# A transformer tower in pipelined steps: the next group's layer norm moved into the step in front

## The chip, the cores and the metric

The kernel runs on one core of a Trainium2 chip. The metric is the time of one execution on the device, in microseconds (us). Three executions of the kernel before took 2711.05 to 2712.44 us, with a median of 2712.24 us.

## The reference

32 sequences of 128 tokens with 256 features are embedded and pass four transformer layers, then a fifth attention with rotary positions, and on the first 16 sequences a mixture of 8 experts.

```
for l in range(4):
    h = layernorm(x, ln1_w[l], ln1_b[l])
    q, k, v = h @ wq[l], h @ wk[l], h @ wv[l]            # 16 heads of 16
    x = x + (softmax(mask(q k^T * scale)) v) @ w_proj[l] + b_proj[l]
    h2 = layernorm(x, ln2_w[l], ln2_b[l])
    x = x + relu(h2 @ w1[l] + b1[l]) @ w2[l] + b2[l]
h = x + rotary_attention(layernorm(x))
out = h + experts(layernorm(h), top_idx, combine_weights)
```

## The kernel before, in words

The 32 sequences are 8 groups of four. A step n works on three groups at once: stage A on group n (layer norm, transposition, queries and keys), stage B on group n-1 (values, and 16 units of attention: four heads of one sequence each), stage C on group n-2 (projection, residual, second layer norm, feed-forward). Steps 0 to 31 have stage A in the tower; steps 32 to 39 have it in the rotary attention; steps 40 and 41 only drain. A step has 16 slots, one unit of stage B in each. `walk` writes the steps for every engine, as loops with two steps in the body (at L275, L282, L287), so that behind every second step of a loop the engines jump back.

What stage A and stage C do in which slot stands in tables (A_TOWER and A_ROTARY at L73 to L75, C_TOWER at L77), and every engine's program is written from them in order of slots. Within a slot TensorE has this order (from L839 on): v products, then the uses of stage A, the unit's transposed scores (L756, L757), the scores of the unit two slots on (L742, L745), the products with v of the unit two slots back (L771, L772), and last the uses of stage C. ScalarE: evacuations of stage A, the four shifts of the next unit (L627), the exponential (L656), evacuations of stage C. VectorE: stage A's second halves, the maxima of the unit two slots on (L1082), the contexts of every second slot (L1087, L1090), then stage C.

All of stage A's uses share one PSUM bank, ps_a. Each is a product or a transposition on TensorE, an evacuation of the rounded half by ScalarE (v L634, t L640, q and k L646), and the remainder by VectorE (L1107, L1113, L1116), which frees the bank for the next (semaphore a_free). "t" is the transposition of the normalised group a_x (L796), "q" and "k" are six products each (L804). In the rotary attention there are also "qs" and "ks", products with swapped weight columns; VectorE multiplies with cosine and sine tables (L1124), adds (L1130), ScalarE rounds (L663) and VectorE takes the remainder one slot later (L1097). Stage C goes over two banks: ct (L815, L670, L1167), pj (L826, residual L1204), statistics in slots 4 and 5, normalisation in slot 6 (c_x, L1004), t (L831, L672, L1169), eight f1 in slots 8 to 11 (L879, L676, L1172, L1176), f2 in slots 12 to 15 (L888, residual L1204).

The layer norm of stage A takes bn_stats (L994) and bn_aggr (L998) on VectorE, the power -0.5 on GpSimd (inv_std, L504 and L506) and the normalisation on VectorE (L1004 into a_x). GpSimd also computes the low half of every unit's probabilities (pr_lo, L531), joins contexts (L512) and adds bias rows (L516).

```python
                if s == 0 and A:
                    if isinstance(n, int) and n < 2:
                        position(n)
                    stats(ln_a, n, ga)
                if s == 1 and A:
                    wait(dve, a_ready, UA - 2)
                    normalise(ln_a, n, ga)
```

When the halves of q, and later of k, are complete, SyncE writes them to memory (L391) and reads them back into the layout of the scores (L400 for q, L405 for k, eight transfers). The scores of the group's first unit (L742 in slot 14) wait for them. Steps 0, 8, 16, 24 also prepare the weights of q, k, v (`prep_a`, "prep a" steps: bias products L900 in slot 2 on TensorE, VectorE in slot 2). Steps 1, 9, 17, 25 prepare the weights of stage C ("prep c" steps: bias products in slot 11, VectorE in slots 12 and 13, L1036 and L1008).

## Time and profile before

| | us |
|---|---|
| median of three runs | 2712.24 |
| lowest, highest | 2711.05, 2712.44 |
| the profiled execution | 2708.1 |
| its span, first to last instruction | 2706.3 |
| TensorE busy | 2269.2 (84%) |
| VectorE busy | 1918.8 (71%) |
| ScalarE busy | 1677.0 (62%) |
| GpSimd busy | 1278.1 (47%) |

The span lies 1.8 us under the profiled execution's own time, and that 4.1 us under the median. TensorE's mean granted clock was 0.953 of full speed. The table averages over tower, rotary steps and experts; a change in the steps has to be read in a step.

### The profile page before, as it was taken

How to read it: one execution, taken by the hardware profiler on the slowest of the kernel's cores; microseconds unless marked ns; L12 is line 12 of the kernel's file. 1: busy time of each engine (PE TensorE's matmuls, PEld its weight loads, DVE VectorE, ACT ScalarE, POOL GpSimd, SP SyncE). 2: the span in 40 equal slices, each digit the busy share in tenths (PEclk: the TensorE clock that was granted, in tenths of full speed). 3: DMA queues.
4: the chain of work that ended last, by engine and by line, in shares of the span. 5: the costliest groups of instructions: out<-in, count | busy, mean ns of one | idle time of the engine just before them, and what ended most of it. 6: DMA issues, size and time to landing. Idle time of an engine off the chain costs nothing.

```text
span 2706.3 us, 66440 instructions
## 1 busy us (share of the span) xinstructions
PE 2269.2 (84%) x22224; PEld 1666.2 (62%) x22224; DVE 1918.8 (71%) x3691; ACT 1677.0 (62%) x4110; POOL 1278.1 (47%) x1533
## 2 busy tenths in 40 slices
PE   3788989988888999888899989888888666667996
PEld 1566667766666666666666666666655444455764
DVE  3777777777777777777777777677777666565653
ACT  0666766656666766666666656666655556567652
POOL 4454445444454444444554444445444334574443
PEclk8899999999999999999999999999999888789998
DMA  6322322223222323422222343222222234333441
GB/s 152 91 56 57 72 58 54 48 64 84 49 48 57 71 55 57 100 49 49 49 48 56 71 72 64 49 49 48 48 48 48 63 72 100 64 92 127 137 135 42
DMA packets 174596, 186.30 MB, mean 69 GB/s; under 512 B 38161, under 2 KB 146577, under 8 KB 174225
## 3 DMA queue, kind: packets, MB, share of 16 engines
q1 hardware_dynamic: 167056, 164.77, 28.1%
q0 software_dynamic: 7168, 16.92, 2.1%
q8 instruction: 192, 3.15, 0.5%
q14 instruction: 180, 1.47, 0.2%
HBM read 129.20 MB, written 52.43 MB: 67 GB/s over the span
## 4 chain that ended last, share of the span: by engine, by line
PE 51%; DVE 19%; issue 14%; DMA 6%; ACT 4%; POOL 4%; DVEq 1%; SPq 1%; ACTq 0%; POOLq 0%
PE ps_c L879 13%; PE ps_c L888 12%; PE ps_a L804 4%; DVE negm L1082 3%; PE ps_a L785 3%; DVE a_x L1004 3%; DMA out_dram<-ks,e_idx 3%; PE ps_s L742 3%; PE ps_s L745 3%; PE ps_st L757 3%; PE ps_st L756 3%; PE ps_c L826 2%; DVE x L1204 2%; DVE c_x L1004 1%; ACT shift L627 1%
## 5 line engine op out<-in xcount | busy, mean ns | idle before, releaser
L531 POOL TENSOR_TENSOR pr_lo<-pr 128x512 f16<-128x512 f32 x640 | 693.5, 1084 | 1104.2 <-ACT pr L656 1088.7
L627 ACT ACTIVATE shift<-mask_ts,negm 128x128 bf16<-128x128 bf16 x2560 | 812.2, 390 | 243.0 <-DVE negm L1082 242.2
L1082 DVE TENSOR_REDUCE negm<-ps_s 128x4 f32<-128x512 f32 x640 | 437.3, 684 | 266.2 <-PE ps_s L745 265.7
L656 ACT ACTIVATE pr<-ps_st 128x512 f32<-128x512 f32 x640 | 371.7, 581 | 106.1 <-PE ps_st L757 106.0
L756 PE MATMUL ps_st<-ident,shift 128*128 128x128 bf16 x2560 | 372.7, 226 | 75.5 <-ACT shift L627 75.5
L879 PE MATMUL ps_c<-c_xt,w1s 128*128 128x512 f16 x1728 | 402.3, 383 | 7.9 <-DVE act L1172 4.8
L757 PE MATMUL ps_st<-qs,ks 128*128 128x128 f16 x2560 | 372.7, 225 | 3.8 <-issue 3.6
L888 PE MATMUL ps_c<-w2s,hid 128*128 128x256 f16 x3072 | 356.2, 272 | 0.7 <-issue 0.3
L756 PEld LDWEIGHTS ps_st<-ident,shift 128*128 128x128 bf16 x2560 | 257.4, 101 | 124.1 <-ACT shift L627 88.4
L742 PE MATMUL ps_s<-mask_ts,ident 128*128 128x512 bf16 x640 | 255.6, 399 | 67.6 <-DMA ks<-stack_d 53.4
L888 PEld LDWEIGHTS ps_c<-w2s,hid 128*128 128x128 f16 x3072 | 290.6, 98 | 34.7 <-DVE hid L1176 0.5
L757 PEld LDWEIGHTS ps_st<-qs,ks 128*128 128x128 f16 x2560 | 259.3, 101 | 42.1 <-issue 6.2
L879 PEld LDWEIGHTS ps_c<-c_xt,w1s 128*128 128x128 f16 x1728 | 159.8, 98 | 184.3 <-issue 7.3
L745 PE MATMUL ps_s<-ks,qs 128*128 128x256 f16 x1280 | 255.9, 283 | 0.0
L1172 DVE TENSOR_SCALAR act<-ps_c,b1c 128x512 f32<-128x512 f32 x256 | 188.1, 747 | 87.3 <-ACT hid L676 87.3
L676 ACT ACTIVATE hid<-ps_c,b1c 128x512 f16<-128x512 f32 x256 | 175.7, 687 | 94.7 <-PE ps_c L879 88.3
L771 PE MATMUL ps_o<-vs,pr 128*128 128x33 f16 x2560 | 214.6, 179 | 23.1 <-DVE o_hl L1090 20.5
L804 PE MATMUL ps_a<-a_xt,wa 128*128 128x512 f16 x768 | 191.1, 386 | 43.3 <-DVE qk_hl L1116 38.5
L771 PEld LDWEIGHTS ps_o<-vs,pr 128*128 128x128 bf16 x2560 | 189.9, 98 | 40.1 <-issue 15.9
L772 PE MATMUL ps_o<-vs,pr_lo 128*128 128x33 f16 x2560 | 211.5, 178 | 0.0
L516 POOL TENSOR_TENSOR x<-x,row 128x256 f32 (+1 forms) x256 | 191.5, 748 | 0.0
L1204 DVE SCALAR_TENSOR_TENSOR x<-ps_c,x 128x512 f32 (+1 forms) x144 | 99.2, 689 | 121.9 <-PE ps_c L888 94.7
(133 smaller groups left out, 3733.3 us busy)
## 6 DMA issues: line engine op xcount, KB each, us to landing
stack_d<-qk_hl SPq DMA_DIRECT2D x80, 512.0 KB, 2.8
qs<-stack_d SPq DMA_DIRECT2D x160, 256.0 KB, 5.0
ks<-stack_d SPq DMA_DIRECT2D x320, 128.0 KB, 4.8
raw_f<-in_L_tok_w_dram SPq DMA_DIRECT2D x8, 1024.0 KB, 5.8
raw_f<-in_L_ffn_W_dram SPq DMA_DIRECT2D x8, 1024.0 KB, 5.4
pr<-in_L_ffn_W_dram SPq DMA_DIRECT2D x7, 1024.0 KB, 6.4
out_dram<-x SPq DMA_DIRECT2D x8, 512.0 KB, 6.9
tokens_d<-c_x SPq DMA_DIRECT2D x4, 512.0 KB, 6.2
```

The source lines that it names most:

```text
L531: nc.gpsimd.tensor_tensor(pr_lo[:, s % 4].rearrange("p h t -> p (h t)"), flat, hi_view(flat), ALU.subtract).then_inc(p_lo, 1)
L627: last = nc.scalar.activation(shift[:, u % 2, h, :], mask_ts[:, :], ACT.Identity, bias=negm[:, u % 4, h:h + 1])
L656: nc.scalar.activation(pr[:, s % 4], ps_st[s % 2][:], ACT.Exp, scale=SCORE).then_inc(p_exp, 1)
L742: mm(dst[:], ident16[:], mask_ts[:, :].unsqueeze(1).broadcast_to([P, 4, T]), start=True, stop=False)
L745: last = mm(dst[:, 2 * z:2 * z + 2, :], qs[:, pi, p, tok(bb)], ks[:, pi, p, :, tok(bb)], start=False, stop=z == 1)
L756: mm(dst[:, h, :], shift[:, u % 2, h, :], ident16[:], start=True, stop=False)
L757: last = mm(dst[:, h, :], ks[:, pb, p, h % 2, tok(bb)], qs[:, pb, p, tok(bb)], start=False, stop=True)
L771: mm(dst, hi_view(pr[:, u % 4, h, :]), v, start=True, stop=False)
L804: last = mm(ps_a[:, :], w, a_xt[:, kt, hx, :], start=z == 0, stop=z == len(terms) - 1)
L879: last = mm(bank[:, :], w[:, hw, kt, P * j:P * j + P], c_xt[:, kt, hx, :], start=z == 0, stop=z == len(terms) - 1)
L888: last = mm(bank[:, D * i:D * i + D], hid[:, hx, kt, T * bb:T * bb + T], w[:, hw, kt, :], start=z == 0, stop=z == len(terms) - 1)
L1082: V.tensor_reduce(negm[:, u % 4, :], ps_s[u % 2][:], AX_X, ALU.max, negate=True).then_inc(mx, 1)
```

## The change

Stage A's layer norm of group n+1 is made in step n: statistics of two sequences in slot 12 and of two in slot 13, the power on GpSimd in slot 14, the normalisation in slot 15. The layer norm of group 0 stands ahead of the first step. Each step gets the number `gn` of the group that follows. In the tower, t moves from slots 4 and 5 to 2 and 3, q from 6 and 7 to 4 and 5, k from 8 and 9 to 6 and 7. In the rotary table, t moves from 2 and 3 to 1 and 2, q and qs from 4 to 6 to 3 to 5, k and ks from 7 to 10 to 6 to 8. VectorE's part of prep a moves from slot 2 to slot 1; the position embedding of group 1 moves from step 1 to slot 0 of step 0. No operation is added to a step or left out. The changed file's line numbers are 4 to 6 higher.

```diff
-A_TOWER = [("t", 0, 4), ("t", 1, 5), ("q", 0, 6), ("q", 1, 7), ("k", 0, 8), ("k", 1, 9), ("v", 0, 0), ("v", 1, 1)]
-A_ROTARY = [("t", 0, 2), ("t", 1, 3), ("q", 0, 4), ("qs", 0, 4), ("q", 1, 5), ("qs", 1, 6),
-            ("k", 0, 7), ("ks", 0, 8), ("k", 1, 9), ("ks", 1, 10), ("v", 0, 0), ("v", 1, 1)]
+A_TOWER = [("t", 0, 2), ("t", 1, 3), ("q", 0, 4), ("q", 1, 5), ("k", 0, 6), ("k", 1, 7), ("v", 0, 0), ("v", 1, 1)]
+A_ROTARY = [("t", 0, 1), ("t", 1, 2), ("q", 0, 3), ("qs", 0, 3), ("q", 1, 4), ("qs", 1, 5),
+            ("k", 0, 6), ("ks", 0, 6), ("k", 1, 7), ("ks", 1, 8), ("v", 0, 0), ("v", 1, 1)]
...
+LN_A_SLOT = 13
...
-                if s == 0 and A:
-                    inv_std(a_mv, a_ve, a_rs, a_mvs, a_ves, a_rstd, n)
+                if s == LN_A_SLOT + 1 and gn is not None:
+                    inv_std(a_mv, a_ve, a_rs, a_mvs, a_ves, a_rstd, n + 1)
...
-                if s == 0 and A:
-                    if isinstance(n, int) and n < 2:
-                        position(n)
-                    stats(ln_a, n, ga)
+                if s == 0 and isinstance(n, int) and n == 0:
+                    position(1)
                 if s > LAG and (s - LAG) % 2 and B:
                     contexts(b, (s - LAG) // 2)
-                if s == 1 and A:
-                    wait(dve, a_ready, UA - 2)
-                    normalise(ln_a, n, ga)
-                if s == PREP_A_SLOT and prep == "a":
+                if s in (LN_A_SLOT - 1, LN_A_SLOT) and gn is not None:
+                    j = s - (LN_A_SLOT - 1)
+                    stats(ln_a, n + 1, gn, range(2 * j, 2 * j + 2))
+                if s == LN_A_SLOT + 2 and gn is not None:
+                    dve.wait_ge(a_ready, UA + 2)
+                    normalise(ln_a, n + 1, gn)
+                if s == PREP_A_SLOT - 1 and prep == "a":
                     prep_a(n, la)
```

What this does to the order of instructions is shown at three places of the tower's loop body. The first is VectorE behind slot 1's maxima, before:

```order
L1086 ISA
L1087 RECIPROCAL rec<-ps_o 128x8
L1088 ISA
L261 REGISTER_ALU
L1090 TENSOR_TENSOR o_hl<-ps_o,rec 128x256
L261 ISA
L1002 REGISTER_ALU
L1004 TENSOR_SCALAR a_x<-x,a_mv,a_rs 128x256 x4
L1081 REGISTER_ALU
L1082 TENSOR_REDUCE negm<-ps_s 128x4
L1165 ISA
L1167 TENSOR_TENSOR cxt<-ps_c,cxt 128x512
```

and with the change (L1118 is the remainder of t, L1173 that of ct):

```order
L1087 TENSOR_REDUCE negm<-ps_s 128x4
L1091 ISA
L1092 RECIPROCAL rec<-ps_o 128x8
L1093 ISA
L262 REGISTER_ALU
L1095 TENSOR_TENSOR o_hl<-ps_o,rec 128x256
L1116 ISA
L1118 TENSOR_TENSOR a_xt<-ps_a,a_xt 128x512
L1086 REGISTER_ALU
L1087 TENSOR_REDUCE negm<-ps_s 128x4
L1171 ISA
L1173 TENSOR_TENSOR cxt<-ps_c,cxt 128x512
```

The four instructions of the normalisation are gone from between the contexts and the maxima (TENSOR_REDUCE), and the first t stands there. The second place is VectorE from slot 15 to the v of the next step, before:

```order
L1081 REGISTER_ALU
L1082 TENSOR_REDUCE negm<-ps_s 128x4
L1087 RECIPROCAL rec<-ps_o 128x8
L1090 TENSOR_TENSOR o_hl<-ps_o,rec 128x256
L1204 SCALAR_TENSOR_TENSOR x<-ps_c,x 128x512
L1104 REGISTER_ALU
L1107 SCALAR_TENSOR_TENSOR vs<-ps_a,vs 128x32x16
```

and with the change:

```order
L1086 REGISTER_ALU
L1087 TENSOR_REDUCE negm<-ps_s 128x4
L1092 RECIPROCAL rec<-ps_o 128x8
L1095 TENSOR_TENSOR o_hl<-ps_o,rec 128x256
L1007 REGISTER_ALU
L1009 TENSOR_SCALAR a_x<-x,a_mv,a_rs 128x256 x4
L1210 SCALAR_TENSOR_TENSOR x<-ps_c,x 128x512
L1109 REGISTER_ALU
L1112 SCALAR_TENSOR_TENSOR vs<-ps_a,vs 128x32x16
```

The normalisation now stands behind slot 15's contexts and ahead of the residual (L1210) and of v's remainder (L1112). The third place is ScalarE in slots 2 and 3, from the shifts of slot 2 on, before:

```order
L627 ACTIVATE shift<-mask_ts,negm 128x128 x4
L261 REGISTER_ALU
L656 ACTIVATE pr<-ps_st 128x512
L667 ISA
L670 ACTIVATE cxt<-ps_c 128x512
L624 REGISTER_ALU
L627 ACTIVATE shift<-mask_ts,negm 128x128 x4
L656 ACTIVATE pr<-ps_st 128x512
L667 REGISTER_ALU
L670 ACTIVATE cxt<-ps_c 128x512
```

and with the change (L645 is the evacuation of t, L675 that of ct):

```order
L632 ACTIVATE shift<-mask_ts,negm 128x128 x4
L262 REGISTER_ALU
L661 ACTIVATE pr<-ps_st 128x512
L672 ISA
L675 ACTIVATE cxt<-ps_c 128x512
L643 REGISTER_ALU
L645 ACTIVATE a_xt<-ps_a 128x512
L629 REGISTER_ALU
L632 ACTIVATE shift<-mask_ts,negm 128x128 x4
L661 ACTIVATE pr<-ps_st 128x512
L672 REGISTER_ALU
L675 ACTIVATE cxt<-ps_c 128x512
```

The evacuation of the second t now comes between the two of ct, ahead of the shifts and the exponential.

## Rows read from the trace of the kernel before

The tower step of these rows is step 5, the rotary step is step 35, and the late stretches are slots 12 and 13 of step 9 and slots 8 to 10 of step 32.

**Rows 1.** The page: span, busy time of each engine.

```profile
span 2706.3 us, 66440 instructions
...
PE 2269.2 (84%) x22224; PEld 1666.2 (62%) x22224; DVE 1918.8 (71%) x3691; ACT 1677.0 (62%) x4110; POOL 1278.1 (47%) x1533
```

**Rows 2.** Windows: halves of a tower step, two late stretches, a rotary step.

```profile
core 0: us, PE busy (x) PEld busy (x) DVE busy (x) ACT busy (x) POOL busy (x), PEclk, DMA share, GB/s
300.70:328.70 28.00, 22.84 (x261) 17.86 (x260) 24.50 (x54) 19.82 (x52) 15.32 (x20) 1.00 0.05 20
328.70:358.70 30.00, 29.98 (x292) 21.25 (x288) 19.67 (x35) 19.79 (x49) 13.17 (x16) 1.00 0.48 90
594.60:603.70 9.10, 7.57 (x88) 6.51 (x87) 8.99 (x15) 3.52 (x10) 4.37 (x5) 1.00 0.18 45
1972.40:1989.30 16.90, 14.21 (x115) 7.76 (x113) 15.45 (x23) 10.05 (x24) 6.01 (x6) 1.00 0.32 65
2139.00:2182.00 43.00, 31.94 (x334) 23.25 (x332) 34.58 (x75) 28.85 (x79) 19.73 (x24) 0.88 0.27 75
2182.00:2192.00 10.00, 1.03 (x15) 0.61 (x12) 0.00 (x0) 1.09 (x4) 2.00 (x3) 0.63 0.75 105
```

**Rows 3.** Timeline (start us, us) of VectorE, tower step, slots 0 to 2.

```profile
304.10 1.40 DVE L994 BATCH_NORM_STATS2 a_st<-x 128x6 f32 x4
...
305.82 0.69 DVE L1107 SCALAR_TENSOR_TENSOR vs<-ps_a,vs 128x512 f16<-128x512 f32 x1
...
307.60 3.41 DVE L1004 TENSOR_SCALAR a_x<-x,a_mv,a_rs 128x256 f32 x4
...
311.53 0.68 DVE L1167 TENSOR_TENSOR cxt<-ps_c,cxt 128x512 f16<-128x512 f32 x1
```

**Rows 4.** Timeline of ScalarE, tower step, slots 2 and 3.

```profile
309.88 0.60 ACT L670 ACTIVATE cxt<-ps_c 128x512 f16<-128x512 f32 x1 [0.82 <-PE ps_c L815]
311.64 1.28 ACT L627 ACTIVATE shift<-mask_ts,negm 128x128 bf16<-128x128 bf16 x4 [1.16 <-DVE negm L1082]
...
313.30 0.58 ACT L670 ACTIVATE cxt<-ps_c 128x512 f16<-128x512 f32 x1
```

**Rows 5.** Timeline of TensorE, tower step, slots 4, 8 and 9.

```profile
311.24 0.60 PE L796 MATMUL ps_a<-cst,a_x 128*128 128x128 f32 x4
...
314.70 1.47 PE L826 MATMUL ps_c<-wp,cxt 128*128 128x256 f16 x12 [0.49 <-DVE cxt L1167]
...
328.76 2.75 PE L879 MATMUL ps_c<-c_xt,w1s 128*128 128x512 f16 x12
331.35 1.46 PE L804 MATMUL ps_a<-a_xt,wa 128*128 128x512 f16 x6
```

**Rows 6.** Timeline of VectorE, tower step, slot 5.

```profile
319.99 0.68 DVE L1204 SCALAR_TENSOR_TENSOR x<-ps_c,x 128x512 f32 x1
```

**Rows 7.** Timeline of VectorE, tower step, slots 15 and 0.

```profile
298.94 0.42 DVE L1090 TENSOR_TENSOR o_hl<-ps_o,rec 128x256 f32<-128x256 f32 x1
300.93 0.69 DVE L1204 SCALAR_TENSOR_TENSOR x<-ps_c,x 128x512 f32 x1 [1.56 <-PE ps_c L888]
302.89 0.69 DVE L1107 SCALAR_TENSOR_TENSOR vs<-ps_a,vs 128x512 f16<-128x512 f32 x1 [1.27 <-ACT vs L634]
```

**Rows 8.** Timeline of GpSimd, tower step, slot 1.

```profile
307.57 1.04 POOL L531 TENSOR_TENSOR pr_lo<-pr 128x512 f16<-128x512 f32 x1 [0.34 <-ACT pr L656]
```

**Rows 9.** Timeline of VectorE, rotary step.

```profile
2140.77 0.69 DVE L1107 SCALAR_TENSOR_TENSOR vs<-ps_a,vs 128x512 f16<-128x512 f32 x1
...
2142.77 1.80 DVE L1004 TENSOR_SCALAR a_x<-x,a_mv,a_rs 128x256 f32 x4
...
2176.44 0.83 DVE L1097 TENSOR_TENSOR qk_hl<-raw_f,qk_hl 128x512 f16<-128x512 f32 x1
```

**Rows 10.** Timeline of TensorE, rotary step, slots 2 and 14.

```profile
2144.62 1.12 PE L796 MATMUL ps_a<-cst,a_x 128*128 128x128 f32 x4 [3.79 <-DVE a_x L1004]
...
2191.73 0.60 PE L742 MATMUL ps_s<-mask_ts,ident 128*128 128x512 bf16 x1 [8.45 <-DMA ks<-stack_d]
```

More of the change, by code:

```diff
@@ L264, in walk, with after @@
     def walk(eng, step, at_layer=None, before_rotary=None):
-        step(0, 0, 0, 0, 0, 0, "t", None, None, "a")
-        step(1, 1, 1, 0, 0, 0, "t", "t", None, "c")
+        def after(g):
+            return (g + 1) % NG if isinstance(g, int) else (g + 1) & (NG - 1)
+        step(0, 0, 0, 1, 0, 0, 0, "t", None, None, "a")
+        step(1, 1, 1, 2, 0, 0, 0, "t", "t", None, "c")
         with eng.Fori(0, L - 1) as l:
@@ L275, in walk @@
             with eng.Fori(0, (NG - 2) // 2) as k:
-                step(l * NG + k * 2 + 2, 0, k * 2 + 2, k * 2, l, l, "t", "t", "t", None)
-                step(l * NG + k * 2 + 3, 1, k * 2 + 3, k * 2 + 1, l, l, "t", "t", "t", None)
-            step(l * NG + NG, 0, 0, NG - 2, l + 1, l, "t", "t", "t", "a")
-            step(l * NG + NG + 1, 1, 1, NG - 1, l + 1, l, "t", "t", "t", "c")
+                step(l * NG + k * 2 + 2, 0, k * 2 + 2, k * 2 + 3, k * 2, l, l, "t", "t", "t", None)
+                step(l * NG + k * 2 + 3, 1, k * 2 + 3, after(k * 2 + 3), k * 2 + 1, l, l, "t", "t", "t", None)
+            step(l * NG + NG, 0, 0, 1, NG - 2, l + 1, l, "t", "t", "t", "a")
+            step(l * NG + NG + 1, 1, 1, 2, NG - 1, l + 1, l, "t", "t", "t", "c")
         if before_rotary:
@@ L373, in _, with step @@
         load_layer(0)
-        def step(n, par, ga, gc, la, lc, A, B, C, prep):
+        def step(n, par, ga, gn, gc, la, lc, A, B, C, prep):
             for which in range(2):
@@ L521, in expert_rows, with step @@
                                     ).then_inc(m_x[e % 2], 16)
-        def step(n, par, ga, gc, la, lc, A, B, C, prep):
+        def step(n, par, ga, gn, gc, la, lc, A, B, C, prep):
             b, c = n - 1, n - 2
@@ L572, in step @@
                     expert_rows(s // (CAP // P), s % (CAP // P))
+        inv_std(a_mv, a_ve, a_rs, a_mvs, a_ves, a_rstd, 0)
         walk(pool, step)
@@ L617, in split_hi, with step @@
             nc.scalar.activation(e_w2s[par][:, 0], e_raw2 if raw2 is None else raw2, ACT.Copy, scale=WS).then_inc(m_h2, 1)
-        def step(n, par, ga, gc, la, lc, A, B, C, prep):
+        def step(n, par, ga, gn, gc, la, lc, A, B, C, prep):
             b, c = n - 1, n - 2
@@ L725, in _, with step @@
         mm = nc.tensor.matmul
-        def step(n, par, ga, gc, la, lc, A, B, C, prep):
+        def step(n, par, ga, gn, gc, la, lc, A, B, C, prep):
             b, c, pb = n - 1, n - 2, 1 - par
@@ L1073, in prep_r, with step @@
                 V.tensor_copy(dst[:, :, :, 1], src[:, :, :, 0]).then_inc(s_fws, 1)
-        def step(n, par, ga, gc, la, lc, A, B, C, prep):
+        def step(n, par, ga, gn, gc, la, lc, A, B, C, prep):
             b, c = n - 1, n - 2
@@ L1218, in _ @@
         V.tensor_copy(ident_h[:], cst[:, 0, :]).then_inc(s_init, 1)
+        position(0)
+        stats(ln_a, 0, 0)
+        normalise(ln_a, 0, 0)
         walk(dve, step)
```

20 lines of the change are left out of this document (10 added, 10 removed).

## The prediction

> **What bounds the kernel now.** The page comes first: TensorE is busy 84% of the span, VectorE 71% [rows 1]. Neither is full, so the bound must change with the place. The windows of one tower step show it [rows 2]: from slot 8 on TensorE works 29.98 of 30.0 us, and nothing but fewer products can shorten that half. From v's first product to the first f1 (28.0 us) it works 22.84 us, VectorE 24.50 us: there a chain of waits between three engines sets the pace, and VectorE, with 3.5 us free, is its tightest link. In a rotary step it is again a chain: TensorE is busy 31.94 of 43.0 us and then does next to nothing for 10 us [rows 2]; its wait of 8.45 us is ended by the read-back of ks [rows 10].
>
> **Tower step, second half.** k1's six products stand between the f1 of slots 8 and 9. Twelve products take 331.35 - 328.76 = 2.59 us [rows 5], so six take 1.30 us. k1 moves to slot 7, into the half where TensorE has 5.2 us free. Gain 1.3 us. The statistics that come into slots 12 and 13 cost VectorE 1.40 us plus 0.4 us for bn_aggr [rows 3] in a half where it has 10.3 us free [rows 2]; TensorE doesn't wait for it there. I cost them at nothing; if that cover is gone, at 1.8 us.
>
> **Tower step, first half.** I follow the chain of stage C, which ends in f1, since stage A's uses are in front of it in each slot.
> - v1's remainder ends at 306.51, as before. In slot 1 the normalisation held VectorE from 307.60 to 311.01 [rows 3]. Behind it stood the maxima on which ScalarE's shifts waited until 311.64 (1.16 us idle), and ct0's remainder (311.53), though ScalarE had ct0's rounded half at 309.88 + 0.60 = 310.48 [rows 3, 4]. With the normalisation gone that remainder starts at about 310.5.
> - In its place t0 and t1 come in: 0.60 us for four transpositions [rows 5], and as much on ScalarE as ct's 0.60 [rows 4]. t1 is rounded from 310.4 to 311.0, the shifts (1.28) end at 312.2, the exponential (0.6) at 312.7, and ct1's rounding starts at 312.65 where it was 313.30 [rows 4]. So 0.6 us are left of the 3.4.
> - pj0 starts at 314.2 instead of 314.70 [rows 5]: 0.5 us. Then q1 stands ahead of pj1, 1.3 us where a t of 0.5 us stood: pj1 is ready 0.3 us later than before. But its residual had waited for VectorE (319.99) [rows 6] and now starts at 319.7.
> - Slots 6 and 7 hold the same kinds of work as before, k instead of q. f1 had started at 328.76 with k0 in front [rows 5]; it starts at about 328.2, since with k0 away the last half of c_x holds it. Gain 0.5 us.
>
> Together 1.8 us a step. Lower bound 0.8: k1's 1.3 less the 0.5 that q1 and q0 could put on stage C. Upper bound 3.0: k0's and k1's 1.3 each, and 0.4 of VectorE's relief. I take 1.8, what the chain gives. Thirty steps, 2 to 31, have A and C in the tower: **-54 us** (-24 to -90).
>
> **The moved normalisation itself.** It starts behind slot 15's contexts, at 298.94 + 0.42 = 299.4 [rows 7]. It took 3.41 us in slot 1, beside GpSimd's pr_lo [rows 3, 8], and 1.80 us in the rotary step [rows 9]. With 1.80 it ends at 301.2, the residual (300.93 before) at 301.9, ahead of v0's remainder at 302.89 [rows 7]: cost nothing. With 3.41 it ends at 302.8, the residual at 303.5, and v0's remainder, and with it v1, is 0.6 us late in every step. I take 1.80, because in slot 15 GpSimd is done soon after. The Trainium skill, page "SBUF — State Buffer", section "Who interferes with whom", says that a VectorE operation that uses both port pairs, which a tensor_scalar can be, and a GpSimd operation exclude each other for a whole instruction. By that rule the duration goes with GpSimd's work at that moment, and the two rows fit it; by slot 1's row alone the sum would be 18 us smaller.
>
> **Prep steps.** In a prep c step VectorE is busy 8.99 of 9.1 us in slots 12 and 13 [rows 2]. There the statistics have no cover: what stands ahead of slot 13's contexts, 1.2 us of them, delays TensorE, four times: **+4.8 us** (0 to +9.6). Prep a takes the normalisation's place on VectorE and costs no more than before; t0 then waits for the bias products as it did.
>
> **Rotary steps 34 to 39.** The cycle is: v1, layer norm, t0, t1, q, qs, k, ks, remainder of ks1, SyncE's transfers, scores of the first unit. From v1's remainder (ends 2141.46) to that of ks1 (ends 2177.27) it takes 35.8 us [rows 9]; from there to the scores at 2191.73 [rows 10] 14.5 us, which stay. t0 started at 2144.62 behind the normalisation [rows 10]; now it can start at 2141.5: 3.1 us. t1 is no longer behind unit 2's products and ct0: 1.2 us. Against this 0.7 us, because stage C's normalisation, which stood between two remainders, falls between ks0 and k1. Net 3.6 us a step; bounds 2 (the layer norm's wait, part of it spent again on stage C) and 5.5 (two slots less as well). Six steps: **-21.6 us** (-12 to -33). The eight reads of ks and their number don't change, nor does a queue get another order.
>
> **Steps 32 and 33** have rotary A and tower C. Slots 8 to 10 take 16.9 us [rows 2]; three slots like those of the tower step's second half, (30.0 - 1.3) / 8 = 3.6 us each, would take 10.8. With ks0 and k1 gone from there, and the wait in slot 1, I take 5 us each: **-10 us** (-4 to -16). **Step 1** has stage A and B only; its layer norm goes off the chain: **-3 us** (0 to -4). **The start**: group 1's position now stands ahead of the first t, **+1.4 us** (0 to +1.4): it goes over the same four sequences as the statistics, which take 1.40 us [rows 3].
>
> **Sum:** -54 + 4.8 - 21.6 - 10 - 3 + 1.4 = -82.4 us against the profiled execution's 2708.1 gives 2625.7; the median lies 4.1 us higher, so **2630 us**. All weak ends together give -29 (2683), all strong ones -143 (2569).
>
> **The rivals.**
> - *Stage C pays for stage A* (slower). Slots 2 to 5 get two more products of 1.3 us on TensorE. If both land on the way ct, pj, residual, f1, less the 0.6 us of the shifts, f1 comes 2.0 us later; k1 gives back 1.3, and v0's delay of 0.6 is added: +1.3 a step, +39 us, with the weak ends elsewhere (+9.6 - 12 - 4 + 1.4) +34: 2746 us. It decides when f1 starts over 1.3 us later behind v than 28.0 us. For it: in slot 4 pj0 already waited for VectorE (0.49 us) [rows 5]. Against it: 5.2 us free on TensorE, and 5.2 us taken from VectorE.
> - *The normalisation in slot 15 is slow.* 3.41 us instead of 1.80: 30 x 0.6 = 18 us less gain, 2648 us. For it: the mean in the tower; against it: GpSimd idle there.
> - *k0 comes free as well.* If the splits of c_x come earlier along with stage C, a step gains 3.0 us: 36 us more, 2594 us.
> - *The change doesn't do what it says.* The orders above show that it does.
>
> **How the numbers follow.** Forecast 60%, k0 free 15%, slow normalisation 12%, stage C pays 6%, the rest (gains smaller than the weak ends, half of it within 0.2%) 7%. The range 2578 to 2680 holds the first three cases up to their outer ends. 0.2%, or 5.4 us, is about what a measurement can tell from no change. Faster 0.90, same 0.04, slower 0.06.
>
> **What would show it.** Right: no L804 between the f1 of slots 8 and 9; those slots about 3.7 us each; a tower step about 56 us; ct1's rounding, pj0 and f1 about half a microsecond earlier behind v; a_x's normalisation about 0.45 us each; rotary steps near 55 us; statistics ahead of L1036 in prep c steps. Wrong: f1 later than 28 us behind v, v's remainder waiting for the residual in slot 0, or a rotary step that keeps its length because the ks transfers land later.

## The result, and the profile after

The changed kernel takes 2624.9 us (median of four runs, 2621.4 to 2628.8) beside 2711.8 us for the kernel before in the same comparison (four runs, 2711.1 to 2712.4): a ratio of 0.9683, 95% interval 0.9667 to 0.9698. That is faster by 3.2%. The forecast was 2630 us, range 2578 to 2680. The profiled execution took 2627.2 us, against 2708.1 us before: 80.9 us less, where the sum said 82.4.

The page after, to be held against [rows 1]. The columns of the last two rows are busy us, mean ns, idle us before and what ended it.

```profile
span 2625.3 us, 66440 instructions
...
PE 2267.7 (86%) x22224; PEld 1663.7 (63%) x22224; DVE 1884.9 (72%) x3691; ACT 1669.8 (64%) x4110; POOL 1281.3 (49%) x1533
...
L884 PE MATMUL ps_c<-c_xt,w1s 128*128 128x512 f16 x1728 | 402.2, 383 | 28.2 <-DVE c_xt L1175 24.4
...
L747 PE MATMUL ps_s<-mask_ts,ident 128*128 128x512 bf16 x640 | 254.6, 398 | 44.4 <-DMA ks<-stack_d 37.5
```

TensorE's work is what it was (2267.7 us against 2269.2), so the 81 us are idle time. New is an idle time of f1: it now waits for the last half of c_x (24.4 us in all), as the prediction expected with k0 gone. VectorE lost 33.9 us of busy time though it does the same 3691 operations. The normalisation of a_x alone lost 52.1 us; other operations got longer, bn_aggr of stage A from 15.3 to 27.5 us:

```profile
L1009 DVE TENSOR_SCALAR a_x<-x,a_mv,a_rs 128x256 f32 (+1 forms) x160 | 68.0, 487 | 1.5 <-POOL a_rs L510 1.5
```

and the same row before, from the list of groups:

```profile
L1004 DVE TENSOR_SCALAR a_x<-x,a_mv,a_rs 128x256 f32 (+1 forms) x160 | 120.1, 810 | 2.3 <-POOL a_rs L506 2.0 <-issue 0.2
```

Windows of tower step 5 after, first from v's first product to f1, then the half behind it up to the next v. They answer to the first two of [rows 2].

```profile
core 0: us, PE busy (x) PEld busy (x) DVE busy (x) ACT busy (x) POOL busy (x), PEclk, DMA share, GB/s
298.60:325.80 27.20, 24.16 (x269) 18.49 (x266) 21.14 (x44) 21.09 (x56) 14.03 (x18) 1.00 0.22 54
325.80:354.50 28.70, 28.50 (x277) 20.67 (x277) 21.59 (x46) 18.29 (x45) 14.69 (x18) 1.00 0.40 62
```

TensorE has 24.16 us of work in the first stretch instead of 22.84 and 28.50 in the second instead of 29.98: k1 has crossed over. VectorE has 21.14 of 27.20 us instead of 24.50 of 28.00: what was its tightest place has 6 us free.

Timelines of step 5 after. VectorE in slots 15, 0 and 5, to be held against [rows 6, 7]:

```profile
297.13 1.52 DVE L1009 TENSOR_SCALAR a_x<-x,a_mv,a_rs 128x256 f32 x4
298.77 0.69 DVE L1210 SCALAR_TENSOR_TENSOR x<-ps_c,x 128x512 f32 x1
300.74 0.69 DVE L1112 SCALAR_TENSOR_TENSOR vs<-ps_a,vs 128x512 f16<-128x512 f32 x1 [1.27 <-ACT vs L639]
...
317.45 0.69 DVE L1210 SCALAR_TENSOR_TENSOR x<-ps_c,x 128x512 f32 x1
```

ScalarE's rounding of ct1, then TensorE: v, pj0, the f1 of slot 8 and of slot 9 [rows 4, 5]:

```profile
310.29 0.60 ACT L675 ACTIVATE cxt<-ps_c 128x512 f16<-128x512 f32 x1
```

```profile
298.57 1.47 PE L790 MATMUL ps_a<-wa,a_xt 128*128 128x256 f16 x12
...
312.04 1.47 PE L831 MATMUL ps_c<-wp,cxt 128*128 128x256 f16 x12
...
326.00 2.75 PE L884 MATMUL ps_c<-c_xt,w1s 128*128 128x512 f16 x12 [0.80 <-DVE c_xt L1175]
...
329.68 2.75 PE L884 MATMUL ps_c<-c_xt,w1s 128*128 128x512 f16 x12
```

Measured from v's first product (300.73 before), ct1's rounding comes after 11.72 us instead of 12.57, pj0 after 13.47 instead of 13.97, the second residual after 18.88 instead of 19.26, f1 after 27.43 instead of 28.03. From one f1 group to the next it is 3.68 us; before it was 4.97, with k1 between them (328.76 to 333.73).

The rotary step 35 after, VectorE and then TensorE, to be held against [rows 9, 10]. The last row is the first scores product, in slot 14.

```profile
2073.47 2.25 DVE L1009 TENSOR_SCALAR a_x<-x,a_mv,a_rs 128x256 f32 x4
...
2078.12 0.69 DVE L1112 SCALAR_TENSOR_TENSOR vs<-ps_a,vs 128x512 f16<-128x512 f32 x1 [1.20 <-ACT vs L639]
...
2109.95 0.81 DVE L1102 TENSOR_TENSOR qk_hl<-raw_f,qk_hl 128x512 f16<-128x512 f32 x1
```

```profile
2100.06 1.72 PE L809 MATMUL ps_a<-a_xt,raw_a 128*128 128x512 f16 x4 [4.09 <-DVE raw_f L1129]
...
2123.92 0.60 PE L747 MATMUL ps_s<-mask_ts,ident 128*128 128x512 bf16 x1 [3.84 <-DMA ks<-stack_d]
```

From the end of v1's remainder to the end of ks1's it takes 2110.76 - 2078.81 = 31.95 us instead of 35.8.

The whole by stretches, from the start of unit 0's exponential in one step to that in the next, worked out from every kernel's trace (a slot's interval, further down, runs from its unit's exponential to that of the slot behind):

```
us                            step 1   steps 2-31   steps 32, 33   steps 34-39
before                          54.8       1816.5     69.5 + 69.6         342.5
after                           57.6       1757.4     70.2 + 65.7         320.5
layer norm moved only           51.9       1774.1     67.6 + 64.3         318.2
tables only                     62.2       1887.4     69.9 + 68.5         344.8
after, old rotary table         57.3       1764.0     66.9 + 64.6         318.8
after, k in 8, 9                51.7       1890.5     68.1 + 65.2         315.9
  and k twice                   53.6       1813.1     70.2 + 66.0         316.5
after, normalisation twice      57.7       1766.8     68.3 + 68.2         334.2
after, statistics twice         58.4       1764.3     69.2 + 65.7         319.2
after, ks0 in slot 7            57.3       1760.2     71.2 + 68.0         318.3
after, tower one slot lower     58.5       1843.1     68.1 + 65.7         316.2
old rotary, q 5, 6, k 7, 8      55.8       1762.5     68.9 + 64.7         318.7
old rotary, step 1 old          54.3       1754.6     68.5 + 64.2         317.6
  and rotary norm ahead         54.3       1761.7     68.0 + 64.6         314.3
```

Five of these kernels have the same tower code in steps 2 to 31 (after, old rotary table, ks0 in slot 7, and the last two), and lie between 1754.6 and 1764.0 us. A difference of up to 9.4 us in that column, from one profiled execution each, says nothing.

An ordinary step (step 7 as an example) went from 57.8 to 55.9 us. The three prep a steps 8, 16, 24 became 2.6, 3.2 and 1.3 us shorter, the prep c steps 9, 17, 25 only 0.5, 0.2 and 0.1 us. Step 32 became 0.7 us longer and step 1 2.8 us longer: those two the prediction had with the wrong sign.

### The profile page after: what moved, and what is told of

Same layout as the page of the kernel before. It is cut to its first block, busy times and chain, and to the rows that moved or that the text cites. A ratio compares the mean times of both kernels' runs of the same rounds, so it can differ in the third digit from the quotient of the medians.

```text
span 2625.3 us, 66440 instructions
## 1 busy us (share of the span) xinstructions
PE 2267.7 (86%) x22224; PEld 1663.7 (63%) x22224; DVE 1884.9 (72%) x3691; ACT 1669.8 (64%) x4110; POOL 1281.3 (49%) x1533
## 4 chain that ended last, share of the span: by engine, by line
PE 55%; DVE 16%; issue 11%; DMA 6%; ACT 5%; POOL 5%; SPq 1%; DVEq 1%; POOLq 0%; ACTq 0%
PE ps_c L884 14%; PE ps_c L893 12%; PE ps_a L809 4%; PE ps_a L790 4%; PE ps_st L762 3%; DMA out_dram<-ks,e_idx 3%; PE ps_st L761 3%; PE ps_s L747 3%; PE ps_s L750 3%; DVE negm L1087 2%; PE ps_c L831 2%; DVE c_x L1009 2%; ACT shift L632 2%; DVE x L1210 1%; PE ps_c L820 1%
## 5 line engine op out<-in xcount | busy, mean ns | idle before, releaser
L884 PE MATMUL ps_c<-c_xt,w1s 128*128 128x512 f16 x1728 | 402.2, 383 | 28.2 <-DVE c_xt L1175 24.4
L893 PEld LDWEIGHTS ps_c<-w2s,hid 128*128 128x128 f16 x3072 | 290.6, 98 | 33.9
L516 POOL TENSOR_TENSOR cx<-o_hl 128x128 f32<-128x128 f32 x320 | 152.4, 476 | 67.6 <-DVE o_hl L1095 65.7
```

What stands on the lines that cost most here:

```text
L884: last = mm(bank[:, :], w[:, hw, kt, P * j:P * j + P], c_xt[:, kt, hx, :], start=z == 0, stop=z == len(terms) - 1)
L893: last = mm(bank[:, D * i:D * i + D], hid[:, hx, kt, T * bb:T * bb + T], w[:, hw, kt, :], start=z == 0, stop=z == len(terms) - 1)
```

## The experiments

All times are medians; the ratio is to the kernel before, timed in the same comparison, with its 95% interval.

**The layer norm alone.** Both tables as before, the moved layer norm as in the change.

```diff
-A_TOWER = [("t", 0, 2), ("t", 1, 3), ("q", 0, 4), ("q", 1, 5), ("k", 0, 6), ("k", 1, 7), ...
+A_TOWER = [("t", 0, 4), ("t", 1, 5), ("q", 0, 6), ("q", 1, 7), ("k", 0, 8), ("k", 1, 9), ...
-A_ROTARY = [("t", 0, 1), ("t", 1, 2), ("q", 0, 3), ("qs", 0, 3), ...
+A_ROTARY = [("t", 0, 2), ("t", 1, 3), ("q", 0, 4), ("qs", 0, 4), ...
```

> Layer norm of the next group in slots 12 to 15 as in the changed kernel, both tables as before. My theory: the two halves of a tower step pay apart. The normalisation leaves slot 1, so ct1, pj0 and f1 come earlier (0.5 to 1.2 us a step, more than in the changed kernel because no transposition comes into slots 2 and 3), but k1 stays between the f1 of slots 8 and 9, so 1.3 us are not gained: 57.9 to 57.0 us a tower step. Rotary steps gain where the normalisation stood ahead of t0 (1 to 3 us of the 3.7). Sum about -27 - 12 - 3: 2670 us (2655 to 2690). Rival, the gain is all in the tables: within 0.2% of the kernel before, 2707 us. Rival, the gain is all in the moved layer norm: 2630 us or less.

Measured: 2629.0 us, ratio 0.9705 (0.9685 to 0.9725). That is outside what I expected of my theory, on the side of the rival that gives the layer norm the whole gain. TensorE in its step 5: v, pj0, the f1 of slot 8 and of slot 9, 4.97 us apart with k1 between them.

```profile
295.21 1.47 PE L790 MATMUL ps_a<-wa,a_xt 128*128 128x256 f16 x12
...
307.88 1.47 PE L831 MATMUL ps_c<-wp,cxt 128*128 128x256 f16 x12 [0.49 <-DVE cxt L1173]
...
321.92 2.75 PE L884 MATMUL ps_c<-c_xt,w1s 128*128 128x512 f16 x12
...
326.89 2.75 PE L884 MATMUL ps_c<-c_xt,w1s 128*128 128x512 f16 x12
```

With nothing of stage A in slots 2 and 3, pj0 comes after 12.67 us and f1 after 26.71: 1.3 us earlier than before, where the change brings 0.6. k1 still stands between the f1 groups. So the half that stage C bounds can give 1.3 us a step; the tables spend 0.7 of these and fetch 1.3 from the other half, 0.6 net. Over steps 2 to 31 that is 42 us for the layer norm alone and 59 for both; the difference of 17 is above the 9 us by which equal code varies. In the other stretches the layer norm alone is as good or better: 2.9 us gained in step 1, 7.2 in steps 32 and 33, 24.3 in steps 34 to 39. In the whole time the two kernels are 4.1 us apart (2629.0 and 2624.9) with intervals that overlap: that the new tables gain anything on top of the moved layer norm is shown for the tower steps and not for the kernel.

**The tables alone.** The layer norm in slots 0 and 1 of its own step, both tables new.

```diff
-                if s == PREP_A_SLOT and prep == "a":
+                if s == PREP_A_SLOT - 1 and prep == "a":
                     prep_a(n, la)
```

> Both new tables, the layer norm in slots 0 and 1 of its own step as before (prep_a in slot 1, behind it, since t0 now stands in slot 2). My theory: k1 leaves the half in which TensorE is full (1.3 us a tower step), but t0 in slot 2 waits for the normalisation until about 311 on the scale of step 5, TensorE stands still behind that wait, and stage C is 0.5 to 1 us later: 57.9 to 57.3 us a step, sum about -18 in the tower, -6 in rotary steps: 2685 us (2665 to 2710). Rival, the tables bring the gain alone: 2640 us or less. Rival, the tables are a loss without the moved layer norm: over 2717 us.

Measured: 2789.3 us, ratio 1.0299 (1.0276 to 1.0322): slower by 3%, over the bound of the second rival and 100 us over what I expected. TensorE's t0 in step 5, and the windows of all engines (columns as above) around its wait:

```profile
328.24 0.65 PE L796 MATMUL ps_a<-cst,a_x 128*128 128x128 f32 x4 [4.13 <-DVE a_x L1004]
```

```profile
325.00:328.00 3.00, 0.00 (x0) 0.00 (x0) 2.97 (x7) 0.32 (x1) 2.37 (x4) 1.00 0.00 0
328.00:332.00 4.00, 3.76 (x31) 3.30 (x32) 1.55 (x3) 2.84 (x7) 0.68 (x1) 0.65 0.01 4
```

TensorE stands still for 4.13 us ahead of t0, and all units of stage B wait behind it; of steps 1 to 31, 28 have such a wait, of 3.3 to 4.9 us, and the three prep a steps one of 2.2 to 2.6. The kernel before has none over 1.4 us in these steps. And then TensorE works at a granted clock of 0.65. How the loss divides between the wait and the clock no run tells. The two parts of the change are not two gains that add up: on top of the moved layer norm the tables take 16.7 us off steps 2 to 31 (and give most of it back elsewhere), without it they add 80 us to the whole.

**The rotary table alone taken back.**

```diff
-A_ROTARY = [("t", 0, 1), ("t", 1, 2), ("q", 0, 3), ("qs", 0, 3), ("q", 1, 4), ("qs", 1, 5), ...
+A_ROTARY = [("t", 0, 2), ("t", 1, 3), ("q", 0, 4), ("qs", 0, 4), ("q", 1, 5), ("qs", 1, 6), ...
```

> The changed kernel with the rotary table as before. My theory: tower steps stay at 56.0 us; steps 34 to 39 lose what the lower slots bring there and keep what the moved normalisation brings: 56 to 57.5 us instead of 54.5, +1.5 to +3 us a step, and steps 32 and 33 move by less than 3 us in either direction, so +9 to +20 us: 2640 us (2634 to 2648). Rival, the rotary gain is all from the moved normalisation: 2625 us, no difference. Rival, all from the table: +22 us or more, 2648 us.

Measured: 2626.2 us, ratio 0.9697 (0.9676 to 0.9718): the first rival, no difference. In steps 34 to 39 the old table takes 318.8 us against 320.5, in steps 32 and 33 131.5 against 135.9. The rotary step's chain with the old table, v1's remainder and ks1's on VectorE, then the next scores on TensorE:

```profile
2080.44 0.69 DVE L1112 SCALAR_TENSOR_TENSOR vs<-ps_a,vs 128x512 f16<-128x512 f32 x1 [1.20 <-ACT vs L639]
...
2111.70 0.87 DVE L1102 TENSOR_TENSOR qk_hl<-raw_f,qk_hl 128x512 f16<-128x512 f32 x1
```

```profile
2127.42 0.60 PE L747 MATMUL ps_s<-mask_ts,ident 128*128 128x512 bf16 x1 [8.88 <-DMA ks<-stack_d]
```

2112.57 - 2081.13 = 31.44 us: in this step the chain is as short without the lower slots. In steps 36 and 37 it is shorter without them, 30.47 and 30.45 us against 33.01 and 32.73 in the changed kernel; over steps 34 to 39 it takes 180.0 us with the old table and 186.7 with the new one, and the stretch behind it, to the next scores, 87.1 and 82.4. What the lower slots do is to put k0 and ks0 into one slot, ahead of its unit; in step 35 TensorE waits 4.09 us there, and 5.0 us less in slot 14 (3.84 instead of 8.88).

**k back among the f1.**

```diff
-A_TOWER = [..., ("q", 0, 4), ("q", 1, 5), ("k", 0, 6), ("k", 1, 7), ...
+A_TOWER = [..., ("q", 0, 4), ("q", 1, 5), ("k", 0, 8), ("k", 1, 9), ...
```

> The changed kernel with k0 and k1 of the tower in slots 8 and 9 as before; t and q as in the change. My theory: twelve products of 0.216 us stand again among the f1, but k0's six stood in a place where the first f1 waited anyway: 1.3 us a tower step, less up to 0.5 us that stage C gains because slots 6 and 7 are emptier: 56.0 to 57.0 us, +30 us, 2655 us (2647 to 2665). Rival, k0 came free as well: +2.6 us a step, +78 us, 2703 us. Rival, the place of k doesn't matter: 2625 us.

Measured: 2746.3 us, ratio 1.0150 (1.0127 to 1.0173): 121 us over the changed kernel, four times my price. Neither theory had that. TensorE's windows in step 5 around its stop, and its timeline from stage C's transposition on to k0:

```profile
core 0: us, PE busy (x), PEclk, DMA share, GB/s
...
327.50:331.50 4.00, 0.01 (x1) 0.78 0.57 132
331.50:337.80 6.30, 6.29 (x36) 0.60 0.46 83
```

```profile
331.51 1.97 PE L836 MATMUL ps_c<-cst,c_x 128*128 128x128 f32 x8 [4.00 <-DVE c_x L1009]
...
333.27 2.77 PE L809 MATMUL ps_a<-a_xt,wa 128*128 128x512 f16 x6
```

With slots 6 and 7 empty of stage A's products TensorE gets through its units and stops for 4.00 us until stage C's normalisation is there. All 30 steps have this stop, of 3.95 to 4.07 us; in the changed kernel it is 0.26 to 0.52 us. The granted clock falls, over steps 2 to 31 to 0.94 in the mean from 0.99, and k0's six products take 2.77 us instead of 1.46. Granted clock and durations are in the rows; that the fall was the cause of the loss was an inference at this point, and the next run was made to test it.

**The same, and k's products done twice.** In slots 6 and 7 six products of the same operands each, into the bank that k0 then overwrites; nobody reads them.

```diff
                 for use in a_uses(A, s):
                     a_use(*use)
+                if A == "t" and s in (6, 7):
+                    pe.wait_ge(a_free, UA + 4)
+                    terms = [(kt, hw, hx) for kt in range(KD) for hw, hx in PASSES]
+                    for z, (kt, hw, hx) in enumerate(terms):
+                        mm(ps_a[:, :], wa[:, 1, hw, kt, P * (s - 6):P * (s - 6) + P], a_xt[:, kt, hx, :],
+                           start=z == 0, stop=z == len(terms) - 1)
```

> The kernel with k0 and k1 in slots 8 and 9 (60.4 us a tower step), and besides, in slots 6 and 7, six products each of the same form and operands, which nobody reads: 12 products more than any other kernel here. New theory, after the run with late k: with slots 6 and 7 empty of stage A's products TensorE stands still while stage C's layer norm runs, its granted clock falls to the lower level (0.65 and 0.68 in the stretches 328 to 334 and 334 to 338 of step 5), and the k products and the first f1 run slowly behind it. Then more products in slots 6 and 7 make the kernel faster: clock 1.00 there, 57.5 to 59 us a tower step, 2660 to 2700 us. Rival, the place of k itself costs (k among the f1, in a half that TensorE fills): the additional products change nothing or add up to 2.6 us a step: 2746 to 2830 us.

Measured: 2680.5 us, ratio 0.9891 (0.9870 to 0.9912). Twelve more products in every tower step make the kernel 66 us faster. The windows that answer to these, the stop and what follows it (columns as there):

```profile
325.60:327.30 1.70, 0.01 (x1) 1.00 1.07 193
327.30:333.50 6.20, 6.19 (x47) 1.00 0.35 63
```

The stop is 1.70 us instead of 4.00, and the clock stays at 1.00, the upper level (2.4 GHz). Over steps 2 to 31 the mean granted clock is back at 0.99. So the fall of the clock behind the stop was the larger part of what late k cost: 66 of the 121 us came back with it, although twelve products a step were added. Step 15 takes 58.2 us, against 60.4 with the longer stop and 55.9 in the changed kernel; the 2.3 us that remain are about what k's twelve products take (2.6), now in a half without idle time.

**The normalisation twice.** Its four operations in slot 15 write a second copy that nobody reads.

```diff
-                    normalise(ln_a, n + 1, gn)
+                    dve.wait_ge(a_rstd, n + 2)
+                    for i in range(GB):
+                        wait(dve, s_dup, n * GB + i)
+                        for dst, done in ((a_x[:, i, :], a_xn), (a_dup[:], s_dup)):
+                            V.tensor_scalar(dst, ...).then_inc(done, 1)
```

> The changed kernel with the four operations of the normalisation in slot 15 done twice (the second result, into a tile of its own, is read by nobody). My theory: the moved normalisation is hidden in slot 15. In the changed kernel it takes 1.52 us from 297.13, the residual follows at 298.77 and v0's remainder only at 300.74, so about 1.2 us of VectorE are free: 1.5 us more cost 0 to 0.4 us a step, 0 to +14 us: 2632 us (2623 to 2643). Rival, VectorE in slot 15 is on the path: 1.5 us a step, +50 us, 2675 us.

Measured: 2652.4 us, ratio 0.9791 (0.9766 to 0.9815): between the two, and by place it is both. In the tower an ordinary step takes 56.0 us (step 7; 55.9 without): hidden, although the double work takes 3.2 us there. But steps 34 to 39 take 334.2 us instead of 320.5, 2.3 us each. There VectorE comes to slot 15 late, behind the wait for ks, and the normalisation stands between that and v0's remainder. So it is off the path in the tower and on it in the rotary steps.

**The statistics twice.**

```diff
+                    wait(dve, s_dup, n * GB + 2 * j)
+                    for i in range(2 * j, 2 * j + 2):
+                        V.bn_stats(a_dup[:, i, :], ...).then_inc(s_dup, 1)
                     stats(ln_a, n + 1, gn, range(2 * j, 2 * j + 2))
```

> The changed kernel with the four statistics operations of slots 12 and 13 done twice (the second result is read by nobody). My theory: they are hidden behind TensorE in ordinary tower steps and in rotary steps and stand open only in slots 12 and 13 of the four prep c steps (1.4 us each): +6 us, 2631 us (2625 to 2637), ordinary tower steps stay at 55.9 us. Rival, the statistics are on the path in every step: 1.4 us x 36, +50 us, 2675 us.

Measured: 2632.3 us, ratio 0.9716 (0.9697 to 0.9736): 7 us for 156 more operations. Where they hide they cost next to nothing (steps 7 and 31: 56.1 and 55.9 us, 55.9 both in the changed kernel), and in step 9 slots 13 and 14 take 1.0 us more together (6.7 + 4.3 instead of 6.0 + 4.0). The sum agrees with what I expected; since medians of the same tower code differ by a few us, it bounds the price more than it measures it.

**ks0 one slot later.**

```diff
-            ("k", 0, 6), ("ks", 0, 6), ("k", 1, 7), ("ks", 1, 8), ...
+            ("k", 0, 6), ("ks", 0, 7), ("k", 1, 7), ("ks", 1, 8), ...
```

> The changed kernel with ks0 of the rotary table in slot 7 instead of 6. In the changed kernel k0 and ks0 share slot 6, TensorE waits 4.09 us for VectorE's product of k0 ahead of ks0, and slot 5's interval is 9.0 us. Theory: the wait only moves the whole of stage B behind it; the end of ks stays where it is (ps_a is handed from product to product), so ks arrives no earlier or later by more than 1 us, and slot 14's wait for the read-back absorbs what the slots in front save: steps 34 to 39 within 1 us a step, 2625 us (2619 to 2631). Rival, the slot-5 wait is real loss: 2 us or more a step on steps 32 to 39, 2609 us or less.

Measured: 2627.8 us, ratio 0.9698 (0.9680 to 0.9717), as the theory had it: in step 35 slot 5's interval falls from 9.0 to 4.1 us and slot 6's rises from 2.8 to 8.4, and steps 34 to 39 take 318.3 us. Steps 32 and 33 take 139.2 us, 3.3 more than with both in slot 6.

**The tower one slot lower still.** With the weights' bias products moved behind v.

```diff
-A_TOWER = [("t", 0, 2), ("t", 1, 3), ("q", 0, 4), ("q", 1, 5), ("k", 0, 6), ("k", 1, 7), ...
+A_TOWER = [("t", 0, 1), ("t", 1, 2), ("q", 0, 3), ("q", 1, 4), ("k", 0, 5), ("k", 1, 6), ...
```

> The changed kernel with t, q and k of the tower one slot earlier still (t 1, 2; q 3, 4; k 5, 6; the products for the weights of a prep a step behind v in slot 1). Theory of the clock: slot 7 is now empty of stage A's products while stage C's layer norm runs. In the changed kernel TensorE's wait there is short; one slot less leaves a stop of 2 to 3 us, between the 1.7 us at which the clock held (late k twice) and the 4.0 us behind which it fell (late k). If it falls: 57 to 60 us a tower step, over 2655 us. If it holds, stage C is the bound of this half and gives nothing: 55.9 us a step, 2625 us (2618 to 2635). I take the second, 60 to 40. Rival, slots are free to move: more than 0.5 us a step gained, under 2610 us.

Measured: 2704.6 us, ratio 0.9988 (0.9977 to 0.9999), 80 us over the changed kernel. The size is in the range that I gave to a falling clock, but the clock did not fall: it is 1.00 from 305 to 342 of this step. Its TensorE timeline, v, t0 and f1:

```profile
307.89 1.47 PE L790 MATMUL ps_a<-wa,a_xt 128*128 128x256 f16 x12
...
313.81 0.65 PE L801 MATMUL ps_a<-cst,a_x 128*128 128x128 f32 x4 [1.51 <-DVE vs L1112]
...
338.11 2.75 PE L884 MATMUL ps_c<-c_xt,w1s 128*128 128x512 f16 x12 [0.55 <-DVE c_xt L1175]
```

t0 is now in v1's own slot. Both use ps_a, so TensorE waits until v1's remainder has left it, with unit 1 and everything of stage C behind. t0 starts no earlier than in the changed kernel, 5.92 us behind v in both; the first product of unit 1 starts 6.41 us behind v instead of 4.24, pj0 16.62 instead of 13.47, and f1 30.22, 2.8 later than in the changed kernel. By its effect this is the first rival of the prediction, stage C paying for stage A, past its own point of decision (1.3 us over 28.0). By its cause it is another: that rival had the two more products on stage C's way, and here units and stage C stand behind a wait for the shared bank. That this wait is the cause is read from the trace; no run took it out.

**A tower table between.** The old rotary table, and t 2, 3; q 5, 6; k 7, 8.

```diff
-A_TOWER = [..., ("q", 0, 4), ("q", 1, 5), ("k", 0, 6), ("k", 1, 7), ...
+A_TOWER = [..., ("q", 0, 5), ("q", 1, 6), ("k", 0, 7), ("k", 1, 8), ...
```

> The changed kernel with the rotary table as before and the tower table between the two: t 2, 3; q 5, 6; k 7, 8. Theory: pj0 comes about 0.3 us earlier behind the first unit since q0 is out of its slot, the first f1 at 24.0 instead of 24.25, but k1 is again in front of it: the second half pays up to 1.3 us and gets back what TensorE had waited for c_xt there (0.8 us in the changed kernel). 0 to +0.5 us a step, 2635 us (2622 to 2645); slots 6 to 8 keep the clock at 1.00. Rival, q0 and q1 are what holds stage C: f1 0.7 us earlier as with the norm alone, 2610 us or less. Rival, the clock falls: over 2655 us.

Measured: 2624.2 us, ratio 0.9689 (0.9672 to 0.9706), within what the theory gave and at its lower end: an ordinary step takes 56.1 us. Between this table and the change's the tower step is flat; one slot lower than the change, and with k in slots 8 and 9, it costs 80 us and more.

**Step 1 with its old slots.** The old rotary table, and the old tower table for stage A of step 1 alone.

```diff
+A_FIRST = [("t", 0, 4), ("t", 1, 5), ("q", 0, 6), ("q", 1, 7), ("k", 0, 8), ("k", 1, 9)]
+FIRST = type("First", (str,), {})("t")
...
-        step(1, 1, 1, 2, 0, 0, 0, "t", "t", None, "c")
+        step(1, 1, 1, 2, 0, 0, 0, FIRST, "t", None, "c")
```

> The changed kernel with the rotary table as before, and stage A of step 1 alone in the slots of the tower table before (t 4, 5; q 6, 7; k 8, 9). Theory: in step 1, which has no stage C, the new table leaves slots 8 and 9 thin ahead of the weight products of slots 10 and 11, and these then run at the lower clock (6.8 us for 32 instead of 5.2); with the old slots step 1 takes 52 us instead of 57.3: -5 us against the kernel with the old rotary table, 2621 us (2615 to 2625). Rival, step 1 is long because of the layer norm of group 2 and the positions on VectorE: no difference, 2626 us.

Measured: 2619.2 us, ratio 0.9669 (0.9646 to 0.9692). Step 1 went from 57.3 to 54.3 us, 3 of the 5 that I expected. The weight products there, from the list of groups between 95 and 118 us after (raw_v, raw_f) and then of the kernel before:

```profile
L917 PE MATMUL ps_a<-raw_v,raw_f 128*128 128x1 f32 x32 | 6.8, 348 | 0.0
```

```profile
L912 PE MATMUL ps_a<-raw_v,raw_f 128*128 128x1 f32 x32 | 5.2, 296 | 0.0
```

and the windows of all engines around them, after and before:

```profile
95.00:100.00 5.00, 1.89 (x11) 1.13 (x11) 4.90 (x7) 2.16 (x7) 2.13 (x2) 0.67 0.65 167
100.00:105.00 5.00, 4.72 (x26) 4.39 (x26) 0.73 (x2) 2.52 (x8) 1.50 (x2) 0.50 1.16 129
```

```profile
95.00:100.00 5.00, 2.92 (x41) 2.16 (x40) 4.89 (x8) 3.40 (x10) 1.86 (x3) 1.00 1.11 226
100.00:105.00 5.00, 5.00 (x33) 4.90 (x32) 0.07 (x1) 1.86 (x6) 1.05 (x2) 0.76 0.49 148
```

After the change TensorE does 1.89 us of work from 95 to 100, ahead of these products, at 0.67, and does them at 0.50, the lower level (1.2 GHz). With the old slots they take 5.3 us: the granted clock falls there too, but behind their start, 1.00 from 97.5 to 99.0 and 0.50 from 99.2 to 102.8. With the layer norm moved alone they take 3.6 us, all at 1.00. The slot interval that holds them is 9.3 us after and 6.9 with the old slots, 2.4 of the 3.0 us that come back.

**The rotary normalisation ahead of slot 15's maxima.** On top of the kernel of the previous experiment, with step 1 in its old slots.

```diff
+                if s == LN_A_SLOT + 2 and gn is not None and A == "r":
+                    dve.wait_ge(a_ready, UA + 2)
+                    normalise(ln_a, n + 1, gn)
                 if s < SLOTS - AHEAD:
...
-                if s == LN_A_SLOT + 2 and gn is not None:
+                if s == LN_A_SLOT + 2 and gn is not None and A == "t":
```

> The kernel with the old rotary table and the old slots in step 1, and in the steps whose stage A is rotary the moved normalisation stands ahead of slot 15's maxima instead of behind its contexts. Theory: VectorE sits idle 10.43 us ahead of those maxima and then does the normalisation (2.26 us from 2060.68) in front of v0's remainder at 2062.86, whose half ScalarE had rounded at about 2062.0. Ahead of the maxima it is free: 0.8 us a step, seven steps (32 to 38), -6 us against the kernel without this edit (2619 us): 2613 us (2606 to 2619), v0's remainder about 0.8 us earlier behind the first maxima of slot 15. Rival, v0's remainder is not on the path that ends in ks: 2619 us, slot 14's interval longer by as much. Rival, the whole 2.26 us come off: 2603 us or less.

Measured: 2618.0 us (five runs), ratio 0.9673 (0.9656 to 0.9690). VectorE in step 35, first without and then with this edit:

```profile
2058.65 0.69 DVE L1091 TENSOR_REDUCE negm<-ps_s 128x4 f32<-128x512 f32 x1 [10.43 <-PE ps_s L754]
...
2060.68 2.26 DVE L1013 TENSOR_SCALAR a_x<-x,a_mv,a_rs 128x256 f32 x4
2062.86 0.68 DVE L1116 SCALAR_TENSOR_TENSOR vs<-ps_a,vs 128x512 f16<-128x512 f32 x1
```

```profile
2060.44 1.38 DVE L1013 TENSOR_SCALAR a_x<-x,a_mv,a_rs 128x256 f32 x4 [2.95 <-POOL a_rs L514]
2068.45 0.69 DVE L1091 TENSOR_REDUCE negm<-ps_s 128x4 f32<-128x512 f32 x1 [6.63 <-PE ps_s L754]
...
2071.87 0.69 DVE L1116 SCALAR_TENSOR_TENSOR vs<-ps_a,vs 128x512 f16<-128x512 f32 x1 [1.30 <-ACT vs L643]
```

v0's remainder follows the first maxima by 3.42 us instead of 4.21, 0.8 us earlier as expected, and steps 34 to 39 take 314.3 us instead of 317.6. The execution time shows nothing of it: 2618.0 beside 2619.2, and the intervals of the two, and of the changed kernel, overlap. These two kernels have the lowest medians of all, some 6 us under the changed kernel's; that they beat it is likely by their stretches (step 1, steps 32 and 33) and not shown by their ratios.

## Why the prediction held, and where it did not

- **Tower steps, -54.** Steps 2 to 31 became 59.1 us shorter; with the price of the three prep c steps among them the forecast was -50.4. The difference is inside what same code varies by. The parts were right as well: k1 1.29 us for 1.3, f1 0.60 us earlier for 0.5, pj0 0.50 for 0.5, the second residual 0.38 for 0.3, ct1 0.85 for 0.65.
- **How these parts belong together** the prediction did not see. It read k1's 1.3 us as the change's gain from the tables and 0.5 as the rest. The run with the layer norm alone shows 1.3 us already there, because stage C runs ahead when no t and q are in front of it, and the run with the tables alone shows that without the layer norm moved the tables lose 2.3 us in an ordinary step (step 15: 60.1 us, 57.8 before). Each sum is right for the two changes together only.
- **The normalisation in slot 15** takes 1.52 us (1.80 forecast), the residual follows at once and v0's remainder still waits 1.27 us for ScalarE: hidden, as said. Doubling it costs an ordinary tower step 0.1 us. The rival with 3.41 us did not come about. In the rotary steps it takes 2.25 us and is on the path; the forecast had it ahead of the chain there (from v1's remainder on), and doubling it showed 2.3 us a step.
- **Prep steps.** 1.2 us each were forecast for prep c; those steps gained 0.3 us on average where the 24 tower steps without a preparation gained 2.1, so the price is about 1.9. Prep a steps gained up to 3.2 us where I expected what the others gain; why stays open.
- **Rotary steps, -21.6.** Measured -22.0, and the chain from v1's remainder to ks1's went from 35.8 to 31.95 us (32.2 forecast). The number was right and one of its two sources wrong: t1's 1.2 us were credited to the lower slots. With the old table the chain takes 31.44 us, and the layer norm's move alone brings 24 us in these steps. The stretch from ks1's remainder to the next scores did not stay at 14.5 us either: in step 35 it is 13.16 after and 14.85 with the old table. Over the six steps the lower slots take 4.7 us off this stretch and put 6.7 on the chain, 4.8 of them in steps 36 and 37: they gain nothing.
- **Steps 32 and 33, -10.** This term failed: measured -3.2, below even its weak end of 4. The prediction took away ks0, k1 and the wait of slot 1, and named nothing that the lower slots would add. Three things did. In step 32 the preparation of the rotary weights (raw_a) now stands on VectorE ahead of t1's remainder, and it is slow there:

```profile
1891.76 1.11 DVE L1077 TENSOR_SCALAR raw_a<-raw_a 128x256 f16<-128x256 f16 x1
...
1893.98 1.14 DVE L1078 COPY raw_a<-raw_a 128x256 f16<-128x256 f16 x1
1895.03 0.68 DVE L1118 TENSOR_TENSOR a_xt<-ps_a,a_xt 128x512 f16<-128x512 f32 x1
```

  3.4 us from first to last (1891.76 to 1895.12) for the four operations, where four of 0.30 us stood before. Then q0 waits for that remainder (1.82 us), from 1894 to 1902 the granted clock is 0.59, and k0 and ks0 in one slot add their wait. That these are the loss is read from the trace, and the last is doubtful: with ks0 one slot later the two steps got 3.3 us longer. What a run shows is that the rotary table brings the loss: with the old one the two steps take 131.5 us, 7.6 less than before.
- **Step 1, -3,** or -1.8 with the price of its prep c. Wrong sign: +2.8. The layer norm's part was right in size, as the run with it alone shows (-2.9), but by luck in part: 1.9 us of it lie in the interval that holds the weight products (4.9 us instead of 6.8), which run at 1.00 there. The tables add 5.7 us: in this step, which has no stage C, they leave TensorE little to do ahead of the weight products, and these run at the lower clock. With the old slots 3 us of that come back, 2.4 of them in the interval of the weight products. The prediction had no term for what a step loses when work is taken out of a place; neither had it any for the granted clock in the tower.
- **The start, +1.4.** Measured +1.1.
- **The sum** came within 1.5 us in the profiled execution, because the tower's surplus (8.7 us) paid for steps 32, 33 (6.8) and part of step 1 (4.6). That is luck in part, and a right total is weak evidence for its terms. Nor does the stated range of 2578 to 2680 hold the prediction's own case up to its ends, as it says: these are 2569 and 2683.

Of the rivals, the one that ends slower was excluded for this change (f1 comes 27.43 us behind v, not over 29.3); its effect was seen one slot lower, by another cause. One that I had not listed, the fall of the clock, made up most of the 121 us that a harmless-looking table cost.

## What to carry to other kernels

Moving an operation that several engines wait behind off the start of a step, to where the engine idles, was nearly the whole gain here (3.0% alone), but what it brings is not its own duration: 1.3 us in an ordinary tower step, where the normalisation had taken 3.41, and 4.0 in a rotary step, where it had taken 1.80. And it must come first: the lower slots for its consumers paid in the tower only behind it, and lost 3% without it. When work is taken out of a stretch, look at what TensorE then does there: if it comes to a stop, the price is paid in the products behind the stop, and a slot table should keep some independent products for each long wait of a neighbour. Test the parts of a change one by one even where the sum is right; here the better half (the layer norm) had three quarters of the gain in the tower and all of it elsewhere, and one part (the rotary table) was worth nothing.
